# A two-layer decoder on eight cores: reciprocal roots, products and weight splits of the second attention rearranged

## The chip, the cores and the metric

The kernel runs on the 8 cores of one Trainium2 chip, four on each of two dies. Each core does the same program on two of the 16 sequences. The metric is the device time of the slowest core in microseconds (us), as a median over runs of the whole program.

A core has TensorE (PE, matmuls and transposes; its weight loads are listed as PEld), VectorE (DVE), ScalarE (ACT), GpSimd (POOL) and SyncE (SP, which issues all DMAs here). Each engine takes its instructions strictly in program order. Engines wait for one another by semaphores that the kernel sets by hand.

## The reference, cut to what matters

Six residual blocks follow one another on x, 16 sequences of 128 tokens, 256 wide, all with a layer norm in front: attention 0, convolution 0, experts 0, attention 1, convolution 1, experts 1. The change lies in attention 1 and in the weights that the experts stages need around it. Attention 1 computes:

```
q = (x @ W_q.T).reshape(B, S, 16, 16)
kv = (x @ W_kv.T).reshape(B, S, 16, 16)
qf, kvf = fft(q, axis=-1), fft(kv, axis=-1)
qf, kvf = qf / norm(qf), kvf / norm(kvf)
kvf = cumsum(kvf, axis=1)
values = ifft(qf * kvf, axis=-1).real
return values.reshape(B, S, D) @ W_o.T
```

## The kernel before, in words

A core holds its two sequences as tiles b = 0, 1 of 128 tokens by 256. The six stages run one after the other; every engine has its own list of instructions, written out in `build`, and the order in that list is the order of work.

**Experts.** Layer 0 has 13 slots of hidden rows (slots 0 to 12; the last is one unit of 96 rows, the others two units of 128), layer 1 has 8 (slots 13 to 20). The matmuls are done in three passes with each fp32 operand split into a high part (ScalarE, `copy_hi`, L120) and a low part (a subtraction, `sub_lo`, L124, on VectorE or GpSimd). `WeightRing` does this for the weights, some slots ahead. `load` (L274, L275) brings a slot into one of 3 raw buffers as soon as GpSimd has counted the slot three earlier as split (`lo_pool`). ScalarE splits the in-weights (128x1024, waits until the output sums of the slot four earlier are done and its split buffer is free) and the out-weights (128x512). The low parts of slots in `ALONE` (0, 1, 2, 14, 15) are made on GpSimd alone in three 128x512 subtractions (`split_lo_alone`: two, `split_lo_last`: one, which counts `lo_pool`). In `experts`, unit by unit, ScalarE does silu of the next unit, then the high copy of the hidden unit, then a ring split for slot + 3 if the slot is below `LAST_SPLIT`; GpSimd does the low part of the hidden unit, then its ring split; VectorE does the gates, and the low part of the very last unit.

Before the change `LAST_SPLIT` is 11 in layer 0, so slots up to 13 are split within experts 0. Slot 14 is split in attention 1 (ScalarE after the two xT copies, GpSimd after it has scaled q), and slot 15 at the end of convolution 1 on ScalarE and at the start of experts 1 on GpSimd.

**Attention 1** (`attention1`). The tokens' norm (`norm_vector`, `norm_gpsimd`: VectorE adds the block's sum to x, L184, takes the statistics, L191 to L199; GpSimd raises the variance to the power -0.5, L229; VectorE applies it, L203) is turned on PE (L236) and copied by ScalarE (L1512). One pair of matmuls per half gives q and kv of all frequencies in one PSUM bank, 512 columns (L1478), columns ordered frequency first, head second. ScalarE squares them (L1516) and copies q to SBUF (L1517). VectorE sums the squares per head, with a stride of 16 columns (L1549); ScalarE takes the root (L1519); VectorE inverts it and corrects the result by a Newton step (L1541 to L1545, each waiting for the one before). VectorE scales kv out of PSUM (L1554), GpSimd scales q in SBUF (L1533). PE forms the running sum over tokens as a matmul with a triangle (L1484). VectorE multiplies q by the sums in six instructions a tile (L1561 to L1567): four products with one PSUM operand, then a subtraction and an addition with both operands in SBUF. PE turns the product (L1489), ScalarE copies it (L1524), PE projects it (L1493).

In between PE does heads of the last convolution ahead of time (`ahead.convolve`, L349 to L351), which ScalarE copies (L450). ScalarE's table for the root is loaded by a dummy instruction, `load_table` (L1507), at the end of experts 0. Convolution 1 then starts with `first_half(0)`, 128x1024 on VectorE (L1599).

Of the kernel before, what the change touches and what calls it, by code (L numbers as in the profile page):

```python
# [15 lines left out]
ALU = mybir.AluOpType  # L16
ACT = mybir.ActivationFunctionType
AX = mybir.AxisListType
# [3 lines left out]
B = BATCH // CORES  # L22
P = 128
S = 128
T = B * S
D = 256
# [18 lines left out]
H1, HF = 16, 16  # L45
RC = slice(2 * H1, 9 * H1)
IC = slice(9 * H1, 16 * H1)
# [34 lines left out]
SLOTS = Layer0.slots + Layer1.slots  # L82
# [1034 lines left out]
def experts(core, ctx, ring, consts, sig, ahead, cfg):  # L1117
# [3 lines left out]
    x, xn, ident, bank = core.x, core.xn, core.ident, core.bank  # L1121
    L, E, tag, phase = cfg.index, cfg.experts, f"f{cfg.index}_", 2 + 3 * cfg.index
    units = layer_units(cfg)
    n0, n_end, s0, s_end = units[0][3], units[-1][3], units[0][0], units[-1][0]
    LAST_SPLIT = Layer0.slots - 2 if cfg.biased else SLOTS
    r_both = consts.r_both[L]
    xT_h = core.sbuf(ctx, tag + "xT_h", [P, DC, T], F32R)
    xT_l = core.sbuf(ctx, tag + "xT_l", [P, DC, T], F32R)
# [6 lines left out]
    s, h = (core.sbuf(ctx, tag + n, [P, 2, T]) for n in "sh")  # L1135
# [162 lines left out]
    def gpsimd(pool):  # L1298
        core.norm_gpsimd(pool, phase)
        if cfg.biased:  # L1300
            ring.split_lo_gpsimd(pool, s0 + 1)
        ring.split_lo_gpsimd(pool, s0 + 2)
        for slot, c, R, n in units:
            if n != n_end:
                hidden_lo(pool, R, n).then_inc(sig.h_lo, 1)
            if c == 1 and slot < LAST_SPLIT:
                ring.split_lo_gpsimd(pool, slot + 3)
            if c == 1 and CH // 2 + slot < CH:

                ahead.pairs(pool, [CH // 2 + slot])  # L1310
# [127 lines left out]
def attention1(core, ctx, ahead, ring):  # L1438
# [3 lines left out]
    ident, bank, phase = core.ident, core.bank, 3  # L1442
    tag = "a1_"
# [1 line left out]
    xT = core.sbuf(ctx, tag + "xT", [P, B, D])  # L1445
    sq = core.sbuf(ctx, tag + "sq", [P, B, 2 * D])
    norm2 = core.sbuf(ctx, tag + "norm2", [P, B, 2 * H1])
    root = core.sbuf(ctx, tag + "root", [P, B, 2 * H1])
    rn = core.sbuf(ctx, tag + "rn", [P, B, 2 * H1])
    scratch = core.sbuf(ctx, tag + "scratch", [P, 2 * H1])  # L1450
    qk = core.sbuf(ctx, tag + "qk", [P, B, 2 * D])
    pp = core.sbuf(ctx, tag + "pp", [P, B, D])
    ii = core.sbuf(ctx, tag + "ii", [P, B, 7 * H1])
    ir = core.sbuf(ctx, tag + "ir", [P, B, 7 * H1])
    pT = core.sbuf(ctx, tag + "pT", [P, B, D])
    ps_n, ps_qk, ps_c = bank[0:2], bank[2:4], (bank[4], bank[6])
    ps_p, ps_o = ps_n, ps_qk
    (xt_done, xT_done, qk_done, sq_done, norm2_done, root_done, q_copied, inverted, v_scaled, q_scaled, sum_done,
     prod_done, pp_done,
     pt_done, pT_done, out_done) = core.sems(  # L1460
         tag, "xt_done xT_done qk_done sq_done norm2_done root_done q_copied inverted v_scaled q_scaled sum_done "
         "prod_done pp_done "
         "pt_done pT_done out_done")
    w = ahead.w
# [1 line left out]
    def by_frequency(t):  # L1466
        return t.rearrange("p (f h) -> p f h", h=H1)

    def by_head(b, half):
        return rn[:, b, half * H1:(half + 1) * H1].unsqueeze(1).to_broadcast([P, HF, H1])  # L1470
# [31 lines left out]
                    turn(b + 1)  # L1502
            last.then_inc(out_done, 1)

    def load_table(act):

        act.activation(root[:, 0, 0:1], ident[:, 0:1], ACT.Sqrt)  # L1507

    def scalar(act, fill):
        for b in range(B):  # L1510
            act.wait_ge(xt_done, b + 1)
            act.activation(xT[:, b, :], ps_n[b][:, 0:D], ACT.Copy).then_inc(xT_done, 1)  # L1512
        ring.split_hi(act, Layer0.slots + 1)
        for b in range(B):
            act.wait_ge(qk_done, b + 1)
            act.activation(sq[:, b, :], ps_qk[b][:, :], ACT.Square).then_inc(sq_done, 1)  # L1516
            act.activation(qk[:, b, 0:D], ps_qk[b][:, 0:D], ACT.Copy).then_inc(q_copied, 1)  # L1517
            act.wait_ge(norm2_done, b + 1)
            act.activation(root[:, b, :], norm2[:, b, :], ACT.Sqrt).then_inc(root_done, 1)  # L1519
        for i in range(B + 1):  # L1520
            fill(i)
        for b in range(B):
            act.wait_ge(pt_done, b + 1)
            act.activation(pT[:, b, :], ps_p[b][:, 0:D], ACT.Copy).then_inc(pT_done, 1)  # L1524

    def gpsimd(pool):
        core.norm_gpsimd(pool, phase)
        for b in range(B):

            pool.wait_ge(q_copied, b + 1)  # L1530
            pool.wait_ge(inverted, b + 1)
            q = by_frequency(qk[:, b, 0:D])
            pool.tensor_tensor(q, q, by_head(b, 0), ALU.mult).then_inc(q_scaled, 1)  # L1533
        ring.split_lo_gpsimd(pool, Layer0.slots + 1)

    def vector(dve, meanwhile):
        def invert(b):

            y, a = rn[:, b, :], norm2[:, b, :]
            dve.wait_ge(root_done, b + 1)  # L1540
            core.settle(dve, dve.reciprocal(y, root[:, b, :]))  # L1541

            core.settle(dve, dve.scalar_tensor_tensor(out=scratch[:, :], in0=y, scalar=-0.5, in1=a, op0=ALU.mult, op1=ALU.mult))
            core.settle(dve, dve.tensor_tensor(scratch[:, :], scratch[:, :], y, ALU.mult))
            dve.scalar_tensor_tensor(out=y, in0=scratch[:, :], scalar=1.5, in1=y, op0=ALU.add, op1=ALU.mult).then_inc(inverted, 1)  # L1545

        def squares(b):
            dve.wait_ge(sq_done, b + 1)
            dve.tensor_reduce(norm2[:, b, :].rearrange("p (a h) -> p a h", a=2),  # L1549
                              sq[:, b, :].rearrange("p (a f h) -> p a h f", a=2, h=H1), AX.X, ALU.add).then_inc(norm2_done, 1)  # L1550

        def scale_values(b):
            dve.wait_ge(inverted, b + 1)
            dve.tensor_tensor(by_frequency(qk[:, b, D:2 * D]), by_frequency(ps_qk[b][:, D:2 * D]), by_head(b, 1),  # L1554
                              ALU.mult).then_inc(v_scaled, 1)

        def multiply(b):
            dve.wait_ge(sum_done, b + 1)
            dve.wait_ge(q_scaled, b + 1)
            c, q, both = ps_c[b][:, 0:D], qk[:, b, :], slice(0, 9 * H1)  # L1560
            dve.tensor_tensor(pp[:, b, both], q[:, both], c[:, both], ALU.mult)  # L1561
            dve.tensor_tensor(ii[:, b, :], q[:, IC], c[:, IC], ALU.mult)
            dve.tensor_tensor(pp[:, b, IC], q[:, RC], c[:, IC], ALU.mult)
            dve.tensor_tensor(ir[:, b, :], q[:, IC], c[:, RC], ALU.mult).then_inc(prod_done, 1)
            dve.wait_ge(prod_done, b + 1)
            dve.tensor_tensor(pp[:, b, RC], pp[:, b, RC], ii[:, b, :], ALU.subtract)
            dve.tensor_tensor(pp[:, b, IC], pp[:, b, IC], ir[:, b, :], ALU.add).then_inc(pp_done, 1)  # L1567

        for b in range(B):
            squares(b)  # L1570
            if b > 0:
                scale_values(b - 1)
            invert(b)
        scale_values(B - 1)
        for b in range(B):
            multiply(b)
        core.norm_vector(dve, phase + 1, lambda b: ps_o[b][:, 0:D], lambda b: dve.wait_ge(out_done, b + 1),
                         together=False, meanwhile=meanwhile)

    stage = Stage(tensor, scalar, gpsimd, vector)  # L1580
    stage.load_table = load_table
    return stage


def convolution1(core, ctx, ring, ahead):
# [29 lines left out]
    def scalar(act):  # L1615
        for b in range(B):
            act.wait_ge(nt_done, b + 1)
            act.activation(nT[:, b::B, :], ps_n[b][:, 0:D].rearrange("p (c s) -> p c s", c=DC),
                           ACT.Copy).then_inc(nT_done, 1)
        ring.split_hi(act, Layer0.slots + 2)  # L1620

    def gpsimd(pool):
        core.norm_gpsimd(pool, phase)
# [38 lines left out]
def build(nc, dram, out):  # L1662
    with ExitStack() as stack:
# [19 lines left out]
        with nc.Block() as block:  # L1683
# [27 lines left out]
            @block.scalar  # L1711
            def _(act):
                a0.scalar(act, lambda: ahead.keep_folds(act, END_ATTENTION0.folds, END_ATTENTION0.banks))
                ahead.keep_folds(act, AT_CONV0.folds, AT_CONV0.banks)
                c0.scalar(act, lambda i: (ahead.keep_folds(act, IN_CONV0[i].folds, IN_CONV0[i].banks),
                                          ahead.keep(act, IN_CONV0[i].heads, IN_CONV0[i].banks)))
                ahead.keep(act, AT_EXPERTS0.heads, AT_EXPERTS0.banks)
                f0.scalar(act, lambda: [ahead.keep(act, place.heads, place.banks) for place in IN_EXPERTS0])
                a1.load_table(act)
                ahead.keep(act, AT_ATTENTION1.heads, AT_ATTENTION1.banks)  # L1720
                a1.scalar(act, lambda i: ahead.keep(act, IN_ATTENTION1[i].heads, IN_ATTENTION1[i].banks))
                ahead.keep(act, AT_CONV1.heads, AT_CONV1.banks)
                c1.scalar(act)
                f1.scalar(act, lambda: None)
# [131 lines left out]
```

## Time and profile before

| what | us |
|---|---|
| runs of the kernel before | 242.62 (median of 3; 240.9 to 243.52) |
| the profiled execution: its time | 241.91 |
| the profiled execution: span of the slowest core (core 2) | 238.4 |
| spans of the eight cores | 233.0 to 238.4 |
| busy on core 2: PE, PEld, DVE, POOL, ACT | 208.9, 191.2, 174.6, 150.4, 127.6 |

The span runs from a core's first to its last instruction; 3.5 us of the execution's time lie outside it. Times in rows are microseconds from the start of the span.

### The profile page before, as it was taken

What the parts mean: (1) busy time and instruction counts of PE and PEld (TensorE: products, weight loads), DVE (VectorE), ACT (ScalarE), POOL (GpSimd) and SP (SyncE); (2) the same over time, 40 slices, a digit from 0 to 9 for tenths busy, and PEclk for the clock granted to TensorE, in tenths of its full rate; (3) what the DMA queues carried; (4) which work ended last, traced back from release to release, by engine and by line L of the source; (5) the groups of instructions that cost most, each with busy time, mean ns of one, the idle gap of its engine ahead of it and who ended that gap; (6) DMA issues with size and microseconds to landing.
All of it is one profiled execution on the core that took longest, in us unless ns stands there. A gap on an engine that the chain in (4) does not pass through costs nothing.

```text
span 238.4 us, 4480 instructions; the slowest of 8 cores (233.0 to 238.4 us)
## 1 busy us (share of the span) xinstructions
PE 208.9 (88%) x1513; PEld 191.2 (80%) x1513; DVE 174.6 (73%) x370; ACT 127.6 (54%) x303; POOL 150.4 (63%) x161
## 2 busy tenths in 40 slices
PE   3398999998977998888899999999959768999994
PEld 2277889998966897788899999988547757999994
DVE  2275876766587599774999998996395996557854
ACT  2325877565761119546577567655722305757631
POOL 2039798676692786883887887773072727566851
PEclk9999999999997999999999999999997999999999
DMA  5993898915922680043346546634003000444001
GB/s 100 220 221 97 214 341 284 261 64 106 297 96 65 227 286 8 1 136 131 132 141 212 171 141 200 200 133 136 0 0 132 3 0 0 135 132 132 3 0 45
DMA packets 16325, 31.01 MB, mean 130 GB/s; under 512 B 2352, under 2 KB 9392, under 8 KB 15920
## 3 DMA queue, kind: packets, MB, share of 16 engines
q1 hardware_dynamic: 16304, 30.74, 43.1%
q8 instruction: 12, 0.20, 0.4%
q14 instruction: 9, 0.07, 0.1%
HBM read 30.48 MB, written 0.26 MB: 129 GB/s over the span
## 4 chain that ended last, share of the span: by engine, by line
PE 59%; DVE 21%; issue 5%; DMA 5%; ACT 4%; SPq 3%; POOL 1%; DVEq 0%; ACTq 0%; POOLq 0%
PE bank L108 15%; PE bank L110 14%; PE bank L109 14%; DMA a_wo_raw<-in_L_attn_Wo 5%; DVE c_oT L1029 4%; PE bank L605 3%; DVE xn L203 3%; DVE taps_sb L408 2%; PE bank L613 2%; DVE c_z L1599 1%; PE bank L1493 1%; PE bank L602 1%; DVE c_oT L1637 1%; PE bank L595 1%; PE bank L427 1%
## 5 line engine op out<-in xcount | busy, mean ns | idle before, releaser
L124 POOL TENSOR_TENSOR f_h_l<-f_h,f_h_h 128x256 fp32r<-128x256 f32 x39 | 32.2, 827 | 27.5 <-ACT f_h_h L120 27.5
L108 PE MATMUL bank<-f_xT_h,in_h 128*128 128x256 f32 (+1 forms) x164 | 46.1, 281 | 0.0
L110 PE MATMUL bank<-f_xT_h,in_l 128*128 128x256 f32 (+1 forms) x164 | 46.1, 281 | 0.0
L109 PE MATMUL bank<-f_xT_l,in_h 128*128 128x256 f32 (+1 forms) x164 | 45.9, 280 | 0.0
L124 POOL TENSOR_TENSOR in_l<-in_raw,in_h 128x512 fp32r<-128x512 f32 x26 | 34.7, 1335 | 0.2 <-ACT in_h L120 0.2
L108 PEld LDWEIGHTS bank<-f_xT_h,in_h 128*128 128x128 f32 (+1 forms) x164 | 30.9, 188 | 0.0
L110 PEld LDWEIGHTS bank<-f_xT_h,in_l 128*128 128x128 f32 (+1 forms) x164 | 30.7, 187 | 0.0
L109 PEld LDWEIGHTS bank<-f_xT_l,in_h 128*128 128x128 f32 (+1 forms) x164 | 30.7, 187 | 0.0
L120 ACT ACTIVATE in_h<-in_raw 128x1024 fp32r<-128x1024 f32 x21 | 22.2, 1056 | 12.5 <-PE bank L110 12.5
L108 PE MATMUL bank<-out_h,f_h_h 128*128 128x256 f32 (+1 forms) x82 | 23.7, 289 | 2.0 <-issue 1.4
L120 ACT ACTIVATE f_h_h<-f_h 128x256 fp32r<-128x256 f32 (+1 forms) x41 | 17.0, 414 | 12.7 <-DVE f_h L1377 9.1
L109 PE MATMUL bank<-out_l,f_h_h 128*128 128x256 f32 (+1 forms) x82 | 23.1, 282 | 0.0
L110 PE MATMUL bank<-out_h,f_h_l 128*128 128x256 f32 (+1 forms) x82 | 23.1, 281 | 0.0
L124 DVE TENSOR_TENSOR out_l<-out_raw,out_h 128x512 fp32r<-128x512 f32 x16 | 21.1, 1322 | 0.1
L229 POOL TENSOR_TENSOR rstd<-vare,minus_half 128x1 f32<-128x1 f32 x12 | 6.5, 550 | 21.7 <-DVE vare L199 21.7
L124 DVE TENSOR_TENSOR in_l<-in_raw,in_h 128x512 fp32r<-128x512 f32 x16 | 11.1, 691 | 9.6 <-ACT in_h L120 9.6
L108 PEld LDWEIGHTS bank<-out_h,f_h_h 128*128 128x128 f32 (+1 forms) x82 | 15.5, 189 | 3.0 <-issue 1.5
L108 PE MATMUL bank<-a_w_h,a_xT_h 128*128 128x512 f32 (+1 forms) x32 | 12.5, 391 | 3.7 <-ACT a_xT_h L120 3.7
L110 PEld LDWEIGHTS bank<-out_h,f_h_l 128*128 128x128 f32 (+1 forms) x82 | 15.5, 189 | 0.0
L109 PEld LDWEIGHTS bank<-out_l,f_h_h 128*128 128x128 f32 (+1 forms) x82 | 15.5, 189 | 0.0
L415 POOL TENSOR_TENSOR ahead_y<-ctxT_sb 128x256 f32<-128x256 f32 x16 | 13.2, 839 | 1.3 <-DMA ctxT_sb<-in_ctxT 1.3
L167 PE MATMUL bank<-ident_sb 128*128 128x128 f32 x64 | 9.8, 307 | 4.0 <-DMA ident_sb<-in_ident 4.0
(206 smaller groups left out, 623.5 us busy)
## 6 DMA issues: line engine op xcount, KB each, us to landing
in_raw<-in_L_in SPq DMA_DIRECT2D x21, 512.0 KB, 3.5
out_raw<-in_L_out SPq DMA_DIRECT2D x21, 256.0 KB, 4.0
taps_sb<-in_taps SPq DMA_DIRECT2D x2, 2048.0 KB, 13.0
a_w_raw<-in_L_attn_Wq SPq DMA_DIRECT2D x4, 512.0 KB, 7.6
a_wo_raw<-in_L_attn_Wo SPq DMA_DIRECT2D x4, 512.0 KB, 7.8
pick_raw<-in_pick SPq DMA_DIRECT2D x1, 1664.0 KB, 10.2
a_w_raw<-in_L_attn_Wk SPq DMA_DIRECT2D x4, 128.0 KB, 6.7
a_w_raw<-in_L_attn_Wv SPq DMA_DIRECT2D x4, 128.0 KB, 7.5
```

What stands on the lines that cost most here:

```text
L108: pe.matmul(out, lh, rh, start=start, stop=False, **more)
L109: pe.matmul(out, lh, rl, start=False, stop=False, **more)
L110: return pe.matmul(out, ll, rh, start=False, stop=stop, **more)
L120: return act.activation(dst, src, ACT.Copy)
L124: return eng.tensor_tensor(dst, src, hi.bitcast(F32), ALU.subtract)
L167: pe.matmul(bank[:, 0:P], self.ident[:, :], self.ident[:, :], start=True, stop=True)
L203: dve.tensor_scalar(self.xn[:, b, :], self.x[:, b, :], self.mv[:, b, 0:1], self.rstd[:, b:b + 1], ALU.subtract, ALU.mult).then_inc(self.xn ...
L229: pool.tensor_tensor(self.rstd[:, b:b + 1], self.vare[:, b:b + 1], self.minus_half[:, 0:1], ALU.pow).then_inc(self.rstd_done, 1)
L408: dve.scalar_tensor_tensor(out=near, in0=self.core.ident[:, :], scalar=self.dcol[:, h:h + 1], in1=near, op0=ALU.mult, op1=ALU.add).then_in ...
L415: pool.tensor_tensor(self.y[:, :, h * CW:(h + 1) * CW, :], by_first(of_head), by_second(of_head), ALU.mult).then_inc(self.pairs_made, 1)
L605: last = pe.matmul(s[:, h * S:(h + 1) * S], qkT[:, m % 2, h * HD:(h + 1) * HD], qkT[:, m % 2, GQ:GQ + HD], start=False, stop=h == REP - 1, ...
L1029: dve.tensor_reduce(per_channel(oT, h - 1), z[:, (h - 1) % RING, :, :, :].rearrange("p a i j -> p a j i"), AX.X, ALU.add).then_inc(o_done, 1)
```

## The change

The two squared halves are written by ScalarE already turned (head first, frequency second), so that VectorE's sum reads them without a stride. The root, its inverse and the Newton step give way to one `pow` on GpSimd per tile, 128x32, with the constant -0.5 spread over the columns; `load_table` goes. Both q and kv are scaled by VectorE straight from PSUM; ScalarE's copy of q and GpSimd's scaling go. The product takes five VectorE instructions: real parts of q times both halves of the sum (224 columns), imaginary parts times each half (112 columns each, one negated), the two unpaired frequencies (32 columns), and one addition of 224 columns. VectorE's order becomes: sum of squares 0, scale kv 0, sum of squares 1, scale q 0, scale kv 1, multiply 0, scale q 1, multiply 1.

Ring splits: slot 14 moves into experts 0 on both engines (`LAST_SPLIT` 12), slot 15 takes its place in attention 1 on ScalarE. On GpSimd two of slot 15's three subtractions come in attention 1, behind a wait for both products (`pp_done`), and the third at the start of experts 1.

```diff
@@ experts
-    LAST_SPLIT = Layer0.slots - 2 if cfg.biased else SLOTS
+    LAST_SPLIT = Layer0.slots - 1 if cfg.biased else SLOTS
...
         if cfg.biased:
             ring.split_lo_gpsimd(pool, s0 + 1)
-        ring.split_lo_gpsimd(pool, s0 + 2)
+            ring.split_lo_gpsimd(pool, s0 + 2)
+        else:
+            ring.split_lo_last(pool, s0 + 2)
@@ attention1, scalar
-        ring.split_hi(act, Layer0.slots + 1)
+        ring.split_hi(act, Layer0.slots + 2)
         for b in range(B):
             act.wait_ge(qk_done, b + 1)
-            act.activation(sq[:, b, :], ps_qk[b][:, :], ACT.Square).then_inc(sq_done, 1)
-            act.activation(qk[:, b, 0:D], ps_qk[b][:, 0:D], ACT.Copy).then_inc(q_copied, 1)
-            act.wait_ge(norm2_done, b + 1)
-            act.activation(root[:, b, :], norm2[:, b, :], ACT.Sqrt).then_inc(root_done, 1)
+            act.activation(sq[:, b, :].rearrange("p (a h f) -> p a h f", a=2, h=H1),
+                           ps_qk[b][:, :].rearrange("p (a f h) -> p a h f", a=2, h=H1), ACT.Square).then_inc(sq_done, 1)
@@ attention1, gpsimd
         for b in range(B):
-            pool.wait_ge(q_copied, b + 1)
-            pool.wait_ge(inverted, b + 1)
-            q = by_frequency(qk[:, b, 0:D])
-            pool.tensor_tensor(q, q, by_head(b, 0), ALU.mult).then_inc(q_scaled, 1)
-        ring.split_lo_gpsimd(pool, Layer0.slots + 1)
+            pool.wait_ge(norm2_done, b + 1)
+            pool.tensor_tensor(rn[:, b, :], norm2[:, b, :], core.minus_half[:, 0:1].to_broadcast([P, 2 * H1]),
+                               ALU.pow).then_inc(inverted, 1)
+        pool.wait_ge(pp_done, B)
+        ring.split_lo_alone(pool, Layer0.slots + 2)
@@ attention1, vector
-        def invert(b):
-            ...
+        def scale(b, half, done):
+            cols = slice(half * D, (half + 1) * D)
             dve.wait_ge(inverted, b + 1)
-            dve.tensor_tensor(by_frequency(qk[:, b, D:2 * D]), by_frequency(ps_qk[b][:, D:2 * D]), by_head(b, 1),
-                              ALU.mult).then_inc(v_scaled, 1)
+            dve.tensor_tensor(by_frequency(qk[:, b, cols]), by_frequency(ps_qk[b][:, cols]), by_head(b, half),
+                              ALU.mult).then_inc(done, 1)
...
-            dve.tensor_tensor(pp[:, b, both], q[:, both], c[:, both], ALU.mult)
-            dve.tensor_tensor(ii[:, b, :], q[:, IC], c[:, IC], ALU.mult)
-            dve.tensor_tensor(pp[:, b, IC], q[:, RC], c[:, IC], ALU.mult)
-            dve.tensor_tensor(ir[:, b, :], q[:, IC], c[:, RC], ALU.mult).then_inc(prod_done, 1)
+            dve.tensor_tensor(two(pp[:, b, real_and_imaginary]), q[:, RC].unsqueeze(1).to_broadcast([P, 2, 7 * H1]),
+                              two(c[:, real_and_imaginary]), ALU.mult)
+            dve.scalar_tensor_tensor(out=cross[:, b, 0, :], in0=q[:, IC], scalar=-1.0, in1=c[:, IC], op0=ALU.mult, op1=ALU.mult)
+            dve.tensor_tensor(cross[:, b, 1, :], q[:, IC], c[:, RC], ALU.mult).then_inc(prod_done, 1)
+            dve.tensor_tensor(pp[:, b, single], q[:, single], c[:, single], ALU.mult)
             dve.wait_ge(prod_done, b + 1)
-            dve.tensor_tensor(pp[:, b, RC], pp[:, b, RC], ii[:, b, :], ALU.subtract)
-            dve.tensor_tensor(pp[:, b, IC], pp[:, b, IC], ir[:, b, :], ALU.add).then_inc(pp_done, 1)
+            dve.tensor_tensor(two(pp[:, b, real_and_imaginary]), two(pp[:, b, real_and_imaginary]), cross[:, b, :, :],
+                              ALU.add).then_inc(pp_done, 1)
...
+        squares(0)
+        scale(0, 1, v_scaled)
+        squares(1)
+        scale(0, 0, q_scaled)
+        scale(1, 1, v_scaled)
+        multiply(0)
+        scale(1, 0, q_scaled)
+        multiply(1)
@@ convolution1, scalar
-        ring.split_hi(act, Layer0.slots + 2)
@@ build, scalar
-                a1.load_table(act)
```

## Rows read from the trace of the kernel before

**Rows 1.** The cores: span and granted clock of two of them.
```profile
core 0: 238.2 us, clock 0.986
...
core 2: 238.4 us, clock 0.985
```

**Rows 2.** The page's chain that ended last: shares of the span by engine.
```profile
PE 59%; DVE 21%; issue 5%; DMA 5%; ACT 4%; SPq 3%; POOL 1%; DVEq 0%; ACTq 0%; POOLq 0%
```

**Rows 3.** Windows of core 2: PE, PEld, DVE, ACT, POOL busy; granted clock; DMA.
```profile
181.00:182.00 1.00, 1.00 (x3) 0.82 (x3) 0.93 (x3) 0.00 (x0) 0.00 (x0) 0.50 0.93 363
...
206.00:208.00 2.00, 2.00 (x19) 2.00 (x18) 1.90 (x4) 1.47 (x4) 1.65 (x2) 1.00 0.00 0
```

**Rows 4.** DVE timeline of core 2: start, duration, line, operation; idle before, releaser.
```profile
162.28 0.42 DVE L124 TENSOR_TENSOR f_h_l<-f_h,f_h_h 96x256 fp32r<-96x256 f32 x1 [0.48 <-ACT f_h_h L120]
...
170.18 1.01 DVE L1549 TENSOR_REDUCE a_norm<-a_sq 128x32 f32<-128x512 f32 x1 [3.22 <-ACT a_sq L1516]
171.48 0.35 DVE L1541 RECIPROCAL a_rn<-a_root 128x32 f32<-128x32 f32 x1 [0.30 <-ACT a_root L1519]
...
174.80 0.42 DVE L1554 TENSOR_TENSOR a_qk<-bank,a_rn 128x256 f32<-128x256 f32 x1
...
176.91 1.33 DVE L1567 TENSOR_TENSOR a_pp<-a_pp,a_ir 128x112 f32<-128x112 f32 x1
...
179.42 0.26 DVE L1567 TENSOR_TENSOR a_pp<-a_pp,a_ir 128x112 f32<-128x112 f32 x1
```

**Rows 5.** ACT timeline of core 2, from the end of experts 0 on.
```profile
155.76 1.06 ACT L120 ACTIVATE in_h<-in_raw 128x1024 fp32r<-128x1024 f32 x1 [1.45 <-PE bank L110]
...
159.32 0.47 ACT L1263 ACTIVATE f_s<-bank,bias 96x256 f32<-96x256 f32 x1 [0.47 <-PE bank L110]
160.99 0.42 ACT L120 ACTIVATE f_h_h<-f_h 128x256 fp32r<-128x256 f32 x1 [1.20 <-DVE f_h L1377]
...
162.26 1.28 ACT L1507 ACT_TABLE_LOAD   x1
163.56 0.20 ACT L1507 ACTIVATE a_root<-ident_sb 128x1 f32<-128x1 f32 x1
164.67 0.38 ACT L450 ACTIVATE ahead_y<-bank 128x256 f32<-128x256 f32 x1 [0.91 <-PE bank L351]
...
169.55 0.60 ACT L1516 ACTIVATE a_sq<-bank 128x512 f32<-128x512 f32 x1 [0.22 <-PE bank L1478]
```

**Rows 6.** POOL timeline of core 2.
```profile
161.48 0.72 POOL L124 TENSOR_TENSOR f_h_l<-f_h,f_h_h 128x256 fp32r<-128x256 f32 x1 [0.79 <-ACT f_h_h L120]
...
176.82 1.29 POOL L124 TENSOR_TENSOR out_l<-out_raw,out_h 128x512 fp32r<-128x512 f32 x1
```

**Rows 7.** PE timeline of core 2.
```profile
159.83 0.28 PE L110 MATMUL bank<-out_h,f_h_l 128*128 128x256 f32 x1
...
162.31 0.36 PE L108 MATMUL bank<-out_h,f_h_h 128*128 128x256 f32 x1 [0.59 <-ACT f_h_h L120]
...
180.02 2.71 PE L1493 MATMUL bank<-fold_w,a_pT 128*128 128x256 f32 x6
```

**Rows 8.** Lines by form, core 2: busy us, mean ns of one; idle before, releasers.
```profile
L229 POOL TENSOR_TENSOR rstd<-vare,minus_half 128x1 f32<-128x1 f32 x12 | 6.5, 550 | 21.7 <-DVE vare L199 21.7
...
L1533 POOL TENSOR_TENSOR a_qk<-a_qk,a_rn 128x256 f32<-128x256 f32 x2 | 1.5, 726 | 7.7 <-DVE a_rn L1545 7.7
...
L124 POOL TENSOR_TENSOR r_both<-r_raw,r_both 128x32 fp32r<-128x32 f32 x1 | 0.3, 256 | 0.0
...
L872 DVE TENSOR_REDUCE a_nmax<-bank 128x4 f32<-128x512 f32 x8 | 5.4, 681 | 2.1 <-PE bank L605 2.0
```

**Rows 9.** DVE timeline of core 0.
```profile
180.50 0.26 DVE L1567 TENSOR_TENSOR a_pp<-a_pp,a_ir 128x112 f32<-128x112 f32 x1
...
183.72 0.40 DVE L203 TENSOR_SCALAR xn<-x,mv,rstd 128x256 f32<-128x256 f32 x1
```

**Rows 10.** PE timeline of core 0, the same projection.
```profile
181.09 1.77 PE L1493 MATMUL bank<-fold_w,a_pT 128*128 128x256 f32 x6
```

More of the change, by code:

```diff
@@ L1447, in attention1 @@
     norm2 = core.sbuf(ctx, tag + "norm2", [P, B, 2 * H1])
-    root = core.sbuf(ctx, tag + "root", [P, B, 2 * H1])
     rn = core.sbuf(ctx, tag + "rn", [P, B, 2 * H1])
-    scratch = core.sbuf(ctx, tag + "scratch", [P, 2 * H1])
     qk = core.sbuf(ctx, tag + "qk", [P, B, 2 * D])
     pp = core.sbuf(ctx, tag + "pp", [P, B, D])
-    ii = core.sbuf(ctx, tag + "ii", [P, B, 7 * H1])
-    ir = core.sbuf(ctx, tag + "ir", [P, B, 7 * H1])
+    cross = core.sbuf(ctx, tag + "cross", [P, B, 2, 7 * H1])
     pT = core.sbuf(ctx, tag + "pT", [P, B, D])
@@ L1457, in attention1 @@
     ps_p, ps_o = ps_n, ps_qk
-    (xt_done, xT_done, qk_done, sq_done, norm2_done, root_done, q_copied, inverted, v_scaled, q_scaled, sum_done,
+    (xt_done, xT_done, qk_done, sq_done, norm2_done, inverted, v_scaled, q_scaled, sum_done,
      prod_done, pp_done,
      pt_done, pT_done, out_done) = core.sems(
-         tag, "xt_done xT_done qk_done sq_done norm2_done root_done q_copied inverted v_scaled q_scaled sum_done "
+         tag, "xt_done xT_done qk_done sq_done norm2_done inverted v_scaled q_scaled sum_done "
          "prod_done pp_done "
@@ L1503, in tensor @@
             last.then_inc(out_done, 1)
-    def load_table(act):
-        act.activation(root[:, 0, 0:1], ident[:, 0:1], ACT.Sqrt)
     def scalar(act, fill):
@@ L1528, in gpsimd @@
         for b in range(B):
-            pool.wait_ge(q_copied, b + 1)
-            pool.wait_ge(inverted, b + 1)
-            q = by_frequency(qk[:, b, 0:D])
-            pool.tensor_tensor(q, q, by_head(b, 0), ALU.mult).then_inc(q_scaled, 1)
-        ring.split_lo_gpsimd(pool, Layer0.slots + 1)
-    def vector(dve, meanwhile):
-        def invert(b):
[L1539 to L1545, printed above, removed]
+            pool.wait_ge(norm2_done, b + 1)
[3 more added lines that the diff above has]
+        ring.split_lo_alone(pool, Layer0.slots + 2)
+    def vector(dve, meanwhile):
         def squares(b):
@@ L1549, in squares @@
             dve.tensor_reduce(norm2[:, b, :].rearrange("p (a h) -> p a h", a=2),
-                              sq[:, b, :].rearrange("p (a f h) -> p a h f", a=2, h=H1), AX.X, ALU.add).then_inc(norm2_done, 1)
-        def scale_values(b):
+                              sq[:, b, :].rearrange("p (a h f) -> p a h f", a=2, h=H1), AX.X, ALU.add).then_inc(norm2_done, 1)
+        def scale(b, half, done):
+            cols = slice(half * D, (half + 1) * D)
             dve.wait_ge(inverted, b + 1)
-            dve.tensor_tensor(by_frequency(qk[:, b, D:2 * D]), by_frequency(ps_qk[b][:, D:2 * D]), by_head(b, 1),
-                              ALU.mult).then_inc(v_scaled, 1)
+            dve.tensor_tensor(by_frequency(qk[:, b, cols]), by_frequency(ps_qk[b][:, cols]), by_head(b, half),
+                              ALU.mult).then_inc(done, 1)
         def multiply(b):
@@ L1559, in multiply @@
             dve.wait_ge(q_scaled, b + 1)
-            c, q, both = ps_c[b][:, 0:D], qk[:, b, :], slice(0, 9 * H1)
-            dve.tensor_tensor(pp[:, b, both], q[:, both], c[:, both], ALU.mult)
-            dve.tensor_tensor(ii[:, b, :], q[:, IC], c[:, IC], ALU.mult)
-            dve.tensor_tensor(pp[:, b, IC], q[:, RC], c[:, IC], ALU.mult)
-            dve.tensor_tensor(ir[:, b, :], q[:, IC], c[:, RC], ALU.mult).then_inc(prod_done, 1)
-            dve.wait_ge(prod_done, b + 1)
-            dve.tensor_tensor(pp[:, b, RC], pp[:, b, RC], ii[:, b, :], ALU.subtract)
@@ L1567, in multiply, with two @@
-            dve.tensor_tensor(pp[:, b, IC], pp[:, b, IC], ir[:, b, :], ALU.add).then_inc(pp_done, 1)
[L1569 to L1576, printed above, removed]
+            c, q, single = ps_c[b][:, 0:D], qk[:, b, :], slice(0, 2 * H1)
+            real_and_imaginary = slice(2 * H1, 16 * H1)
+            def two(t):
+                return t.rearrange("p (a n) -> p a n", a=2)
@@ L1578, in vector @@
                          together=False, meanwhile=meanwhile)
-    stage = Stage(tensor, scalar, gpsimd, vector)
-    stage.load_table = load_table
-    return stage
+    return Stage(tensor, scalar, gpsimd, vector)
 def convolution1(core, ctx, ring, ahead):
```

## The prediction, made before the result was known

> **What bounds the kernel now.** I read the cores first: core 2 sets the end with 238.4 us, core 0 follows at 238.2 [rows 1], so what helps core 2 alone is worth 0.2 us. The chain that ended last lies 59% on PE and 21% on VectorE [rows 2]. The windows show where each holds: in experts 1 PE is busy 2.00 of 2.00 us at the full clock, and in attention 1 it waits, and at 181 us it runs at a granted clock of 0.50, the 1.2 GHz level [rows 3]. So a microsecond won or lost ahead of experts 1 reaches the end whole, and one inside experts 1 off PE is worth nothing.
>
> In attention 1 the timelines show a chain that changes engine at each step. VectorE's strided sum of the first squares starts at 170.18 and takes 1.01; the inverse of the root follows at 171.48, then the Newton step; the second kv half is scaled at 174.80, and the last product ends at 179.42 + 0.26 = 179.68 [rows 4]. The squares themselves had started on ScalarE at 169.55 [rows 5]. One product took 1.33 us [rows 4] against 0.26 for the same work later, because GpSimd's split ran from 176.82 to 178.11 [rows 6]: VectorE ended 0.13 us after it. I read this as follows: an instruction of VectorE with both inputs in SBUF waits for GpSimd's running one. The four products with a PSUM input ran beside the first split at full speed.
>
> At the end of experts 0 the chain is as tight: PE waits 0.59 us for ScalarE's copy of a hidden unit, by way of GpSimd's low part, and goes on at 162.31 [rows 7].
>
> **Where the sum is made.** It is made against the profiled execution, 241.91 us with a span of 238.4 [rows 1]; the runs' median, 242.62, lies 0.71 above it, so I add the change to the median. About 1% (2.4 us) is what a measurement of this kernel can tell from no change.
>
> **Part 1, slot 14's split in experts 0: +1.3 us.** ScalarE now does it between the last hidden copies. The in-weights must wait for slot 10's output sums, whose last matmul ends at 159.83 + 0.28 = 160.11 [rows 7]; in the pattern before, that wait costs ScalarE 1.45 us, unnoticed [rows 5]. Queued behind it on ScalarE is silu of the last unit: it moves from 159.32 [rows 5] to 160.2 + 0.96 = 161.16 (the 1.06 less the 0.1 by which two instructions overlap). The copy of slot 11's second unit follows at 161.52 in place of 160.99 [rows 5]: +0.53. GpSimd's low part moves from 161.48 [rows 6] to 162.0 and PE's sums from 162.31 to 162.84. Then come 0.62 for the out-weights (half the columns) and the last unit's copy, which waits for silu and two gates: about 162.6 to 163.0.
>
> GpSimd, free at 162.7, starts on three splits of about 1.29 each [rows 6]. VectorE's low part of the last unit, at 162.28 before [rows 4], is now ready at 163.07, has two SBUF inputs, and is held until the first split ends at 163.96; it ends at 164.23. PE, done with the unit before at 162.84 + 0.78 = 163.62, waits until 164.33 for what it started at 163.09: +1.24. GpSimd's splits end near 166.75; the norm's power, queued behind them, is due at 166.7: +0.1. Sum 1.3. Bounds: 0, if the split fits ScalarE's idle 1.20 us [rows 5]; 2.6, if statistics too are held for a further 1.29. I take 1.3, which is built from the nearest rows. SP's load of slot 17 is issued when slot 14 is counted, some 12 us sooner, and slot 18's is released at the start of experts 1; nothing is queued behind them, and both are split only within experts 1: 0.
>
> **Part 2, attention 1: -2.6 us.** The contiguous sum of 512 columns takes 0.68 (the row-maximum of the same size) [rows 8] in place of 1.01. The price of the power, p, is shown by no row. Lower end: one column takes 0.55 [rows 8]; ordinary operations of GpSimd go from 0.256 at 32 columns to 0.726 at 256, 2.1 ns a column [rows 8], so 0.55 + 31 x 0.002 = 0.61. Upper end: an ordinary operation of one column would be 0.19, so the power itself costs 0.36 there, and if each column pays that, 0.19 + 32 x 0.36 = 11.7. The nearest row is the one-column power, and so I stay near the lower end: 8 ns a column, four times an ordinary one, p = 0.8.
>
> In core 2's old clock: squares 0 at 169.55 [rows 5], sum 170.18 to 170.87, power 0 from 170.98 (0.11 to cross to GpSimd); scale kv 0 from 171.02 + p; sum 1 issues 0.34 later and ends at 172.05 + p; power 1 from 172.15 + p to 172.15 + 2p; scale kv 1 to 172.6 + 2p (0.42 [rows 4]). Scale q 0 sits in the wait for power 1. Multiply 0 is 0.29 + 0.18 + 0.18 + 0.11 to issue, the wait on the second cross product, and the addition of 224 columns at 0.37 (112 take 0.26 [rows 4]): 1.31. Scale q 1 adds 0.3, multiply 1 the same 1.31: the last product ends at 175.45 + 2p. Against 179.68 the gain is 4.23 - 2p, with p = 0.8 **2.6 us**. It holds the loss to GpSimd's splits that goes, since these now wait for both products. Two powers are on the path, so each 0.1 us of p costs 0.2; with part 1 in, the gain is gone at p = 1.5.
>
> Two bounds belong here. Squaring with a 64-byte stride out of PSUM: below nothing it can't go, and if it is slowed as the strided sum was (1.01 against 0.68) it costs up to 0.4 on the first tile and little on the second; I take 0, since ScalarE is a different reader. The rule of the Trainium skill that speaks against this edit is in "Advanced Engine Details and Errata", PSUM Cachelines: every two consecutive fp32 elements should be contiguous for best throughput. No row here shows ScalarE reading PSUM so; by the rule, as an estimate, the sum would be some 0.4 worse, still within 1%. Second, the table: squares ran only after the root's table was loaded. If they need a load of their own, 1.28 [rows 5] falls where ScalarE idles 0.22 ahead of them [rows 5]: +1.06. I take 0, since plain copies run under every table.
>
> **Part 3, dropping the root's table load: 0.** It ran from 162.26 to 163.54, the next instruction began 0.02 later, and the copy after that waited 0.91 for PE [rows 5]: hidden. The Trainium skill, "ScalarE: Activation LUTs", What ACT_TABLE_LOAD costs, adds a drain of about 1380 ns to the load; the 0.02 disagrees, so the row decides. By an estimate from that page the load would have reached 164.92, and dropping it would win 0.25.
>
> **Part 4, slot 15's splits: +0.3 us.** Let T be the last product's end. On core 0, T was 180.50 + 0.26 = 180.76 and the norm of tile 0 was applied at 183.72, T + 2.96 [rows 9]. Now GpSimd starts 0.1 after T on two splits of 1.29 [rows 6], free at T + 2.65; the power of 0.55 [rows 8] queued behind them ends at T + 3.2, and the norm is applied at T + 3.25: +0.3. Bounds: 0, if the heads of the convolution that PE does meanwhile hide it; 1.6, if VectorE's statistics are held for one split. The split that leaves convolution 1 on ScalarE and the two that leave experts 1 on GpSimd lie beside a full PE: 0. The one that stays there still holds VectorE's second norm as before.
>
> **Part 5, the clock: -0.2 us.** Core 2's projection took 2.71 at 1.2 GHz [rows 3, 7] where core 0 took 1.77 [rows 10]; ahead of it PE had idled and worked by turns. With a shorter chain PE idles less, and I expect the full clock. Core 0 then sets the end: 0.2 [rows 1]. Bounds 0 and, if every core that runs there slow is the slowest of its run, 0.9.
>
> **Sum:** 1.3 - 2.6 + 0.3 - 0.2 = -1.2 us; 242.62 - 1.2 = **241.4 us**.
>
> **Rivals.**
> A dear power (slower): the power works through its columns one after another, and VectorE, with nothing but scale q 0 to do, stands in front of each. For it: one column costs 0.36 more than any ordinary operation. Against it: one column can't tell a fixed price from one per column. It decides from p = 2.7 on (net +2.6); at p = 3.0 the net is +1.3 + 1.8 + 0.1 = +3.2: 245.8 us.
>
> Everything hides (faster): the power is at its floor, 0.61 (gain 3.0), ScalarE's idle time takes slot 14's split, and the cold stretch counts in most runs (0.9): -3.0 - 0.9 + 0.3 = -3.6, or -3.0 with part of it: 239.6 us. For it: ScalarE's 1.20 us of idle [rows 5]. Against it: the split's wait comes first in the queue.
>
> The change doesn't do what it says: GpSimd's splits are taken from the products but hold something else, the last low part and the statistics; part 1 is 2.6 and part 4 is 0.3, or the squares need their table: about 242.6 us. Against it: single-input reductions of VectorE ran beside GpSimd unslowed.
>
> **Chances.** Forecast 0.52, everything hides 0.26, a dear power 0.15, no gain 0.07. The range 239.0 to 245.0 goes halfway into the two outer cases. Faster by over 1%: the second case less a tenth of it, plus the forecast's cheap end, 0.30; slower by over 1%: the dear power, 0.15; within 1%: the rest, 0.55.
>
> **What would show it.** The changed profile should show: the power 128x32 at 0.6 to 1.5 us; sums of squares at 0.68; all products of attention 1 under 0.45; the time from the first squares to the last product's end down from 10.1 to about 7.5; silu of the last unit of experts 0 behind the split, and PE idle for over 1 us more at that end; squares without a table load; a clock of 1.00 in the projection. The prediction is wrong if the power takes 2.7 or more, or if the end of experts 0 keeps its pace.

## The result, and the profile after

The changed kernel takes **251.37 us** (median of 4 runs, 250.59 to 252.53) against 242.87 for the kernel before (median of 4, 240.9 to 243.52): ratio 1.0379, 95% interval 1.0333 to 1.0426. It is slower by 8.5 us; 241.4 had been forecast, with 239 to 245 as the range. Here and below a median is over all runs, and a ratio leaves out executions in a slower state, in which the cores of one die run longer at a lower clock.

In the page's costliest groups of the changed kernel, one new line explains most of it (columns as in [rows 8]):

```profile
L1523 POOL TENSOR_TENSOR a_rn<-a_norm,minus_half 128x32 f32<-128x32 f32 x2 | 10.8, 5425 | 6.7 <-DVE a_norm L1531 6.7
```

The power of 128x32 costs 5.43 us, where 0.8 had been taken. The page's chain that ended last now runs through it, with 5% on POOL in place of 1% [rows 2]; its list by line gives `POOL a_rn L1523` 4%:

```profile
PE 62%; DVE 20%; POOL 5%; issue 5%; ACT 4%; DMA 3%; SPq 0%; ACTq 0%; DVEq 0%; POOLq 0%
```

The DVE timeline of core 3, now the slowest (span 248.8 us), shows who stands in front of the power; it answers [rows 4]:

```profile
162.94 1.18 DVE L124 TENSOR_TENSOR f_h_l<-f_h,f_h_h 96x256 fp32r<-96x256 f32 x1 [0.48 <-ACT f_h_h L120]
...
172.97 0.69 DVE L1531 TENSOR_REDUCE a_norm<-a_sq 128x32 f32<-128x512 f32 x1 [4.32 <-ACT a_sq L1511]
179.20 0.42 DVE L1537 TENSOR_TENSOR a_qk<-bank,a_rn 128x256 f32<-128x256 f32 x1 [5.54 <-POOL a_rn L1523]
179.54 0.68 DVE L1531 TENSOR_REDUCE a_norm<-a_sq 128x32 f32<-128x512 f32 x1
180.13 0.41 DVE L1537 TENSOR_TENSOR a_qk<-bank,a_rn 128x256 f32<-128x256 f32 x1
185.75 0.42 DVE L1537 TENSOR_TENSOR a_qk<-bank,a_rn 128x256 f32<-128x256 f32 x1 [5.20 <-POOL a_rn L1523]
186.09 0.38 DVE L1549 TENSOR_TENSOR a_pp<-a_qk,bank 128x224 f32<-128x224 f32 x1
...
188.48 0.39 DVE L1555 TENSOR_TENSOR a_pp<-a_pp,a_cross 128x224 f32<-128x224 f32 x1
```

VectorE waits for the whole of each power, one after the other: its second sum of squares stands in its list behind the first scaling, so the second power can't be asked for sooner. The contiguous sums (0.69, 0.68) and the products (0.39 at most) are as quick as forecast. The POOL timeline of core 3 gives the powers, and the splits that now stand ahead of and behind them (compare [rows 6]):

```profile
162.56 1.28 POOL L124 TENSOR_TENSOR in_l<-in_raw,in_h 128x512 fp32r<-128x512 f32 x1
...
173.74 5.43 POOL L1523 TENSOR_TENSOR a_rn<-a_norm,minus_half 128x32 f32<-128x32 f32 x1 [5.53 <-DVE a_norm L1531]
180.29 5.42 POOL L1523 TENSOR_TENSOR a_rn<-a_norm,minus_half 128x32 f32<-128x32 f32 x1 [1.13 <-DVE a_norm L1531]
188.95 1.26 POOL L124 TENSOR_TENSOR in_l<-in_raw,in_h 128x512 fp32r<-128x512 f32 x1 [3.23 <-DVE a_pp L1555]
```

ScalarE's timeline of core 3 has silu of the last unit of experts 0 (96x256) right behind the moved split's first instruction:

```profile
160.08 1.06 ACT L120 ACTIVATE in_h<-in_raw 128x1024 fp32r<-128x1024 f32 x1 [1.36 <-PE bank L110]
161.04 0.45 ACT L1263 ACTIVATE f_s<-bank,bias 96x256 f32<-96x256 f32 x1
```

PE, in its own timeline, waits 1.10 us there where it had waited 0.59 [rows 7], and 0.58 more ahead of the last unit; in attention 1 it waits 4.41 us for the first scaling:

```profile
162.70 0.36 PE L108 MATMUL bank<-out_h,f_h_h 128*128 128x256 f32 x1 [1.10 <-ACT f_h_h L120]
...
164.22 0.37 PE L108 MATMUL bank<-out_h,f_h_h 96*128 96x256 f32 x1 [0.58 <-issue]
...
179.77 1.19 PE L1483 MATMUL bank<-a_qk,before_sb 128*128 128x256 f32 x2 [4.41 <-DVE a_qk L1537]
```

The windows of core 3 (columns as in [rows 3]) show the second cost. PE's clock fell to about half at the end of experts 0 (on cores 0, 3 and 4), and again, on all eight cores, once PE had stood still behind the first power:

```profile
162.00:164.00 2.00, 0.94 (x6) 0.77 (x6) 1.48 (x3) 0.73 (x2) 2.00 (x3) 1.00 0.74 274
164.00:166.00 2.00, 1.78 (x9) 1.81 (x10) 0.84 (x3) 0.00 (x0) 2.00 (x2) 0.61 0.06 16
166.00:168.00 2.00, 2.00 (x12) 2.00 (x12) 1.47 (x8) 0.38 (x1) 1.35 (x3) 0.54 0.24 55
...
176.00:178.00 2.00, 0.00 (x0) 0.00 (x0) 0.00 (x0) 0.00 (x0) 2.00 (x1) 1.00 0.00 0
178.00:180.00 2.00, 0.23 (x1) 0.26 (x2) 0.80 (x2) 0.00 (x0) 1.16 (x1) 0.52 0.00 0
180.00:182.00 2.00, 2.00 (x8) 1.77 (x8) 0.55 (x2) 0.00 (x0) 1.71 (x1) 0.50 0.00 0
...
190.00:192.00 2.00, 2.00 (x7) 1.37 (x7) 0.00 (x0) 0.38 (x1) 1.44 (x2) 0.56 0.00 0
```

To see where the time goes in every kernel, I cut the DVE timeline of each core at four events: the start of the last gate of experts 0 (the 96x256 scalar_tensor_tensor), the start of the first sum of squares, the end of the last product, the end of convolution 1's last reduction. Worked out from those timelines, in us:

| kernel, core | gate starts at | gate to first sum | first sum to last product | to end of convolution | rest of the span |
|---|---|---|---|---|---|
| before, core 2 | 160.87 | 9.31 | 9.50 | 15.04 | 43.68 |
| after, core 3 | 161.53 | 11.44 | 15.90 | 15.99 | 43.94 |
| growth | +0.66 | +2.13 | **+6.40** | +0.95 | +0.26 |
| before, mean of 8 | 160.00 | 9.31 | 9.51 | 14.09 | 43.80 |
| after, mean of 8 | 159.31 | 10.58 | 15.90 | 15.41 | 44.45 |

The growth between the slowest cores adds up to 10.4, that of the largest span (238.4 to 248.8). The execution's time grew by 8.7 (241.91 to 250.59), as less of it lies outside the span; no view shows why. The attention's column is the same on all cores to 0.02. The gate's start scatters between cores by some 5 us in both kernels; behind the gate ahead of it, it comes 0.77 later (1.62 in place of 0.85 on core 2).

### The profile page after: what moved, and what is told of

Its sections match the earlier page's. It is cut to its first block, busy times and chain, and to the rows that moved or that the text cites. A ratio compares the mean times of both kernels' runs of the same rounds, so it can differ in the third digit from the quotient of the medians.

```text
span 248.8 us, 4464 instructions; the slowest of 8 cores (242.1 to 248.8 us)
## 1 busy us (share of the span) xinstructions
PE 211.7 (85%) x1513; PEld 194.1 (78%) x1513; DVE 172.9 (70%) x362; ACT 125.1 (50%) x297; POOL 159.7 (64%) x161
## 4 chain that ended last, share of the span: by engine, by line
PE 62%; DVE 20%; POOL 5%; issue 5%; ACT 4%; DMA 3%; SPq 0%; ACTq 0%; DVEq 0%; POOLq 0%
PE bank L108 15%; PE bank L110 14%; PE bank L109 14%; POOL a_rn L1523 4%; DVE c_oT L1029 4%; PE bank L605 3%; DMA a_w_raw<-in_L_attn_Wq 3%; DVE xn L203 3%; DVE taps_sb L408 2%; PE bank L613 1%; DVE c_z L1586 1%; PE bank L595 1%; PE bank L602 1%; DVE c_oT L1623 1%; DVE stats L191 1%
## 5 line engine op out<-in xcount | busy, mean ns | idle before, releaser
L450 ACT ACTIVATE ahead_y<-bank 128x256 f32<-128x256 f32 x16 | 6.1, 383 | 22.8 <-PE bank L351 22.7
L1523 POOL TENSOR_TENSOR a_rn<-a_norm,minus_half 128x32 f32<-128x32 f32 x2 | 10.8, 5425 | 6.7 <-DVE a_norm L1531 6.7
## 6 DMA issues: line engine op xcount, KB each, us to landing
taps_sb<-in_taps SPq DMA_DIRECT2D x2, 2048.0 KB, 10.7
```

Of the source, the lines that this page charges most:

```text
L450: act.activation(self.y[:, :, h * CW:(h + 1) * CW, :], as_pairs(self.core.bank[banks[step % 2]][:, 0:CB * PAIRS]), ACT.Copy).then_inc(self ...
L1523: pool.tensor_tensor(rn[:, b, :], norm2[:, b, :], core.minus_half[:, 0:1].to_broadcast([P, 2 * H1]), ALU.pow).then_inc(inverted, 1)
```

## The experiments

Theory A: the power's price, twice on the path, is the loss. Rivals: B, other parts of the change cost it, the moved splits above all; C to G as the expectations name them. Each ratio is to the kernel before on the same chip.

**Back to the Newton step.** The changed kernel with root, reciprocal and Newton step again:

```
-pool.tensor_tensor(rn[:, b, :], norm2[:, b, :], ..., ALU.pow)
+act.activation(root[:, b, :], norm2[:, b, :], ACT.Sqrt)
...
+invert(b)      # the lines of before, on VectorE
```

> The changed kernel with the power taken out again: ScalarE's root, VectorE's reciprocal and Newton step and the dummy table load are back, all else stays as changed. Theory A (the power's 5.43 us, twice on the path, is the cause): each tile's root costs about 1.3 us as before, so the time falls by 2 x 4.1 = 8.3 and by a further 1 us of slow clock, to 241 to 243.5 us. Theory B (the moved splits at the end of experts 0 and the slow clock behind them are the cause): it stays above 247 us.

242.13 us, ratio 0.9997 [0.9947, 1.0046]; first sum to last product 7.36 us. Without the power nothing is left of the loss.

**The power alone.** The kernel before with that one replacement, the other way round.

> The kernel before with one part of the change: the power on GpSimd in place of root, reciprocal and Newton step; splits, q scaling on GpSimd and six products stay as before. Theory A: +8.3 us and the slow clock, and q scaling queued behind the second power, 250.5 to 254 us. Theory B: at most 246 us.

250.80 us, ratio 1.0365 [1.0274, 1.0456]; first sum to last product 17.34 us. The power alone makes a loss as large as that of the whole change.

**The moved splits alone**, and **the moved splits put back** in the changed kernel:

```
-LAST_SPLIT = Layer0.slots - 2 if cfg.biased else SLOTS
+LAST_SPLIT = Layer0.slots - 1 if cfg.biased else SLOTS
...
-ring.split_lo_gpsimd(pool, Layer0.slots + 1)
+pool.wait_ge(pp_done, B)
+ring.split_lo_alone(pool, Layer0.slots + 2)
```

> The kernel before with the other part alone: slot 14 split in experts 0, slot 15 in attention 1 and on GpSimd behind both products. Theory A: +1.3 at the end of experts 0 (up to 2.5 on cores where the clock falls), -1.8 because the products are no longer held, +0.3 at the next norm: 242 to 244.5 us. Theory B: 247 us or more.

> The changed kernel with the splits of slots 14 and 15 put back where they were; power and products stay as changed. Theory A: the end of experts 0 gets its 1.3 us back, the last products are held again by up to 1.3 us: 249 to 251.5 us. Theory B: 246 us or less.

Alone: 242.46 us, 0.9979 [0.9929, 1.0029], no change. Put back: 249.52 us, 1.0308 [1.0191, 1.0424]. B falls. But with the splits alone, no change in time is a gain and a loss: first sum to last product falls from 9.51 to 7.55, and gate to first sum grows from 9.31 to 10.59 in the mean (12.44 on one core), behind a gate that comes 0.78 later.

**What the power costs by size.** Eight powers at the end of GpSimd's list, in the kernel before:

```
+pool.tensor_tensor(core.probe_out[:, 0:n], core.probe_in[:, 0:n],   # n = 1 ... 64
+                   core.minus_half[:, 0:1].to_broadcast([P, n]), ALU.pow)...
```

> The kernel before, and at the very end of GpSimd's program eight extra powers of 128 partitions by 1, 2, 4, 8, 12, 16, 32 and 64 columns of the constant 2.5; only their durations are looked at. Theory A: GpSimd pays for the power by the element, about (5.43 - 0.55) / 31 = 0.157 us a column above 0.55 us for one column, whatever the values: 1 column 0.55, 2 columns 0.7, 4 columns 1.0, 8 columns 1.65, 12 columns 2.3, 16 columns 2.9, 32 columns 5.4, 64 columns 10.5 us. Rival D: a fixed price for any power above one column (a table or a program that is fetched): 2 columns already take about 5 us and 64 not much more. Rival E: the values or the buffers of the attention make it dear: 32 columns of a constant take 1 us or less.

The instructions of that line by form, core 5 (busy us, mean ns of one):

```profile
L1739 POOL TENSOR_TENSOR probe_out<-probe_in,minus_half 128x64 f32<-128x64 f32 x1 | 10.5, 10518 | 0.1
L1739 POOL TENSOR_TENSOR probe_out<-probe_in,minus_half 128x32 f32<-128x32 f32 x1 | 5.4, 5414 | 0.1
L1739 POOL TENSOR_TENSOR probe_out<-probe_in,minus_half 128x16 f32<-128x16 f32 x1 | 2.9, 2894 | 0.1
L1739 POOL TENSOR_TENSOR probe_out<-probe_in,minus_half 128x8 f32<-128x8 f32 x1 | 1.6, 1633 | 0.1
L1739 POOL TENSOR_TENSOR probe_out<-probe_in,minus_half 128x2 f32<-128x2 f32 x1 | 0.7, 707 | 0.1
L1739 POOL TENSOR_TENSOR probe_out<-probe_in,minus_half 128x1 f32<-128x1 f32 x1 | 0.5, 548 | 0.1
```

From 16 to 32 columns 2.52, from 32 to 64 5.10: 0.16 us a column, and 0.39 that each instruction pays once. D and E fall: the price goes with the columns, and the attention's values have no part in it.

**The dose.** The changed kernel with the power on 16 columns, and on 1; the other factors are a constant, so those heads' q or kv are not normalised.

```
-pool.tensor_tensor(rn[:, b, :], norm2[:, b, :], ..., ALU.pow)
+pool.tensor_tensor(rn[:, b, 0:16], norm2[:, b, 0:16], ..., ALU.pow)
```

> The changed kernel with each power on 16 of its 32 columns; the other 16 columns (the keys' factors) are set to a constant, so the keys are not normalised. Theory A (the power stands twice on the path, at 0.157 us a column): each power 2.9 us, the stretch from the first sums of squares to the last product shorter by 2 x 2.5 = 5.0 us, time 251.4 - 5.0 = 246.3 us, ratio to the kernel before about 1.015. If the colder clock behind the powers goes too, 245 us. Rival D (fixed price): no change, 251 us, ratio 1.035.

> The changed kernel with each power on 1 of its 32 columns; the other 31 are set to a constant, so neither queries nor keys are normalised but for one head. Theory A (the size of one term, the power's price, is all that failed in the forecast): each power 0.55 us, the stretch shorter by 2 x 4.9 = 9.8 us, time 251.4 - 9.8 = 241.6 us, which is what the forecast's sum gives for a price of 0.55 (240.9), ratio 0.993 to 0.996. Rival C (other parts of the change are dear as well, the strided squares or the moved splits): 244 us or more, ratio above 1.005.

16 columns: 247.07 us, 1.0245 [1.0167, 1.0323], first sum to last product 10.86. The stretch is shorter by 5.04, as A has it, and D falls; the ratio is 1% above A's 1.015, which lies just outside the interval. The clock behind the powers stayed low: 15.61 from the last product to the end of the convolution, in the mean. 1 column: 242.54 us, 1.0022 [0.9977, 1.0067], and 6.18. With p = 5.43, 2.91 and 0.55 the stretch is 15.90, 10.86 and 6.18: 5.06 + 2p to within 0.04, as A has it. But the total with 1 column is not below the kernel before, although the stretch is 3.3 us shorter than before: A's 0.993 to 0.996 is missed, and C's 1.005 isn't reached. So a second term is wrong.

**The second term.** The same kernel with the splits of slots 14 and 15 back on ScalarE where they were, and GpSimd's splits of slot 14 set apart from the products:

```
+ring.split_lo_in(pool, Layer0.slots + 1)     # behind the norm: first input half
 ...
 pool.wait_ge(pp_done, B)
+ring.split_lo_out(pool, Layer0.slots + 1)    # the output half
 ...
+ring.split_lo_last(pool, s0 + 1)      # experts 1: second input half
```

> The changed kernel with the power on 1 of 32 columns (the other 31 factors are a constant, so only one head is normalised), and the splits of slots 14 and 15 put back where the best version has them. Theory A (beside the power, the moved splits were mis-sized: they lengthen the end of experts 0 by 0.55 us on every core, delay its last gate by 0.7 us, and on two or three of eight cores the stretch grows by another 1 to 2.7 us with a lower granted clock, and the slowest core sets the time): the stretch from the last gate to the first sums of squares is 9.31 us on all eight cores, that to the last product 6.18 us, time 1.5 to 3 us less than with the moved splits, ratio to the kernel before 0.983 to 0.990. Rival G (the splits are not what ate the gain): ratio 0.998 to 1.006 as with the moved splits.

239.23 us, 0.9858 [0.9805, 0.9911]: gate to first sum is 9.31 on all eight cores again. G falls. In four profiles with slot 14's split in experts 0 (after, Newton, splits alone, 1 column), 12 of 32 cores spend 10.7 to 12.6 us there, all of them with the clock down to 0.50 in it, and the others 9.85 (with 16 columns, 3 of 8 more spend 10.8 to 12.5); in seven with it in its old place, none of 56 cores is off 9.31 by more than 0.01. The windows of the better version below, core 3, show that stretch at the full clock, where core 3 of the changed kernel had 0.61 and 0.54:

```profile
160.00:162.00 2.00, 1.42 (x12) 1.25 (x11) 0.87 (x3) 1.56 (x3) 0.72 (x1) 1.00 0.92 314
162.00:164.00 2.00, 2.00 (x19) 1.94 (x18) 1.67 (x7) 0.82 (x3) 0.00 (x0) 1.00 0.14 52
164.00:166.00 2.00, 1.99 (x16) 1.65 (x16) 1.01 (x4) 1.26 (x4) 1.07 (x2) 1.00 0.03 8
```

That is not the whole of what ate the gain. Against the kernel before, in the mean of the eight cores, 1 column wins 3.33 in the attention and 0.13 in the convolution; the end of experts 0 takes back 0.79 at the gate and 1.27 behind it, and the rest of the span 1.22 (45.02 in place of 43.80). That last part is the clock again: it fell to 0.50 at the start of experts 1 on five cores, whose rest is 45.4 to 46.4, and not on the others (43.8 to 44.1). With the splits put back it fell there on two cores, and the mean is 44.36. That the splits lengthen the end of experts 0 is shown; what they do at the start of experts 1 is not.

**A better version**, with the Newton step, the same splits, and the change's squares, q scaling and five products; and **the kernel before with those GpSimd splits alone**:

> The changed attention (squares turned, q scaled from PSUM, five products) with root, reciprocal and the Newton step of before, and the splits of slot 14 and 15 given back their old places except those of GpSimd: the split of slot 14's first half early behind the norm, its output half behind the last product, its second half with slot 15's in experts 1. Theory A: the stretch from the first sums of squares to the last product takes 7.4 us as in the kernel with the Newton step (9.5 before, of which 1.8 were two held products), and the last held sum in experts 0 falls back from 1.18 to 0.42 us: 2 to 3 us faster than before, about 240 us, ratio 0.988 to 0.992. Rival: what the attention gains is taken back in the projection and experts 1, ratio 0.998 to 1.002.

> The kernel before with one thing changed: GpSimd's splits of slot 14 in the second attention stand apart from the products (first input half right behind the norm, output half behind the last product, second input half at the start of experts 1). Theory A (of the attention's 9.51 us from the first sums of squares to the last product, 1.96 were VectorE products held while GpSimd split): the stretch takes 7.55 us, the end of experts 0 stays as before, time 242.9 - 1.9 = 241 us, ratio 0.990 to 0.994. Rival F (the five products, the turned squares and q's scaling from PSUM are what makes the best version fast): ratio 0.998 to 1.002.

The first: 239.82 us, 0.9893 [0.9858, 0.9929], first sum to last product 7.36. The second: 239.74 us, 0.9856 [0.9809, 0.9902], and 7.55. Both beat both kernels, and the measurement doesn't tell them apart, so rival F falls: no gain of the five products and the turned squares can be measured. The second is faster than A had it (0.990 to 0.994): its stretch is shorter by the 1.96 expected, the ratio by some 3.5 us, and no view shows the rest. The POOL and DVE timelines of the second, core 2: the output half now begins behind the last product, and the products that took 1.33 [rows 4] and 0.98 before take 0.27. The line of the kernel before, core 2, beside GpSimd's first split:

```profile
176.01 0.98 DVE L1566 TENSOR_TENSOR a_pp<-a_pp,a_ii 128x112 f32<-128x112 f32 x1
```

The second kernel:

```profile
177.72 1.27 POOL L124 TENSOR_TENSOR out_l<-out_raw,out_h 128x512 fp32r<-128x512 f32 x1 [2.16 <-DVE a_pp L1581]
```

```profile
175.93 0.27 DVE L1580 TENSOR_TENSOR a_pp<-a_pp,a_ii 128x112 f32<-128x112 f32 x1
176.12 0.27 DVE L1581 TENSOR_TENSOR a_pp<-a_pp,a_ir 128x112 f32<-128x112 f32 x1
...
177.38 0.27 DVE L1581 TENSOR_TENSOR a_pp<-a_pp,a_ir 128x112 f32<-128x112 f32 x1
```

That agrees with a rule of the Trainium skill, "SBUF — State Buffer", SBUF: two separate sides: a VectorE operation with two SBUF inputs and a GpSimd one that reads SBUF exclude each other for the whole instruction. Where GpSimd's splits ran beside the products again, in the changed kernel with the splits put back, the DVE and POOL timelines of core 2 have one addition of 224 columns held again, 1.38 in place of 0.39:

```profile
184.94 1.38 DVE L1552 TENSOR_TENSOR a_pp<-a_pp,a_cross 128x224 f32<-128x224 f32 x1
```

```profile
184.80 1.27 POOL L124 TENSOR_TENSOR in_l<-in_raw,in_h 128x512 fp32r<-128x512 f32 x1
```

## Why the prediction was wrong

- **The step that failed: the price p.** The rest of part 2's working holds to 0.24: the gain is 4.23 - 2p, and with p = 5.43 it is a loss of 6.63; measured +6.39. The size taken, 0.8, was wrong. Its two ends, 0.61 and 11.7, held the truth, but the value was put "near the lower end" because the nearest row was the one-column power. That row itself said that a power costs 0.36 more than any ordinary operation there, and gave no reason to think that this is paid once. Of the 0.55, 0.39 is paid once and 0.16 by the column, thirty-two times.
- **The rival.** The dear power, given 0.15, is what happened, with its mechanism and the point from which it decides (2.7); its example of p = 3.0 was still too cheap. With p = 5.43 the prediction's own sum is 1.3 + 6.63 + 0.3 - 0.2 = +8.0, 250.7 us, 0.7 below what was measured. That closeness is in part luck: part 5 had the wrong sign, and the clock's loss at the end of experts 0 stood in no term, while less of the time lay outside the span.
- **Part 1, +1.3.** The mechanism was as forecast: silu of the last unit at 161.04 behind the split from 160.08, VectorE's last low part held (1.18 in place of 0.42), the gate 0.77 late and the stretch behind it 0.54 longer, together 1.31 on the cores whose clock held. What was missed is that with PE's longer waits there (1.10 and 0.58 in place of 0.59) the clock fell on some cores, 0.9 to 2.7 us more; that the waits are what lets it fall is read from these rows and wasn't tested apart from the splits. On the slowest core with 1 column the later gate and the longer stretch make 4.06 us (0.80 and 3.26), more than the 3.33 won; in the mean they make 2.06.
- **The rest of part 2.** Squares read from PSUM with a stride took 0.60, as the contiguous ones did [rows 5], with no table load ahead of them: both side bounds are 0. The rule weighed there, of the Trainium skill, "Advanced Engine Details and Errata", PSUM Cachelines, that every two consecutive elements should be contiguous, is not borne out by this read of ScalarE.
- **Part 3**, 0: not measured by itself; ScalarE has no table load there any more, and waits for PE as before.
- **Part 4, +0.3**: from the last product to the end of the convolution 13.95 with slot 15's splits behind the products and a full clock, 13.78 without: +0.17.
- **Part 5, the clock, -0.2**: the wrong way. It hung on a shorter chain; the powers made PE idle longer, and the projection ran at 0.56 in the window 190 to 192, behind windows at 0.50, as core 2 had shown before [rows 3]. From the last product to the end of the convolution the mean grew from 14.09 to 15.41. With one column the stretch is 13.95 to 13.97 on every core, with 32 it is 14.96 to 15.99: 1.0 to 2.0 us that the power costs beside its own time.

What is open: why the clock falls on some cores and not on others that do the same. At the start of experts 1 it fell too, to 0.50: on three cores of the changed kernel (core 0: window 208 to 210), four of the better version (core 1: 198 to 200), seven of the kernel before with GpSimd's splits set apart, and none of the kernel before (but on one core of the same kernel with the eight powers at its end). Where the clock fell there, that last run aside, the rest of the span is 45.2 to 46.4, elsewhere 43.6 to 44.7. With so few profiles it stays open whether an edit sets this off; both faster kernels still lose it.

## What to carry to other kernels

Before an operation is moved to another engine on the critical path, measure it at its real size; where the trace has it at one size only, ask whether its excess over an ordinary operation is paid once or by the element, and weigh the dear end in full if nothing says which. A part that is "the same work elsewhere" is costed at what it holds up: here it made PE wait in a place where the clock then fell on some of eight cores, and the slowest core sets the time. What paid was smaller than the change: keeping GpSimd's splits away from VectorE's two-input products was worth 1.4% (0.98 to 1.91), and nothing that can be measured came on top of it.

## What the runs showed of the hardware that was not expected

- GpSimd's power takes 0.39 + 0.16 us a column (128 partitions; 0.55 at 1, 10.52 at 64), while a product of 128x256 takes 0.726 [rows 8]: a column of the power costs as much as some 57 columns of the product, on average (0.726 / 256 = 0.0028).
- With PE idle for 4.41 us behind the first power, the granted clock of core 3 fell to 0.50, the 1.2 GHz level, and stayed there through 2.00 us of busy PE (180 to 182) and the second wait, until about 191 us. In the kernels with the power on 16 or 32 columns it fell on every core; without such a power it fell between the first sum and the convolution only in the kernel before (cores 2 and 4, about 180) and in the same kernel with the eight powers at its end (two cores).
- ScalarE's read of PSUM with a stride of 64 bytes cost nothing (0.60).
